# Attention to experts, taken by chunks: late routing in the last attention units, the last chunk inside the expert loop

## The chip, the cores and the metric

One core of one Trainium2 chip runs one program. The metric is the device time of one execution in microseconds (us); the median of several executions is compared, before and after.

## The reference

A net of two layers works on 2048 tokens of 128 features, with 32 batches of 64 context rows of 96 features. Cut to what matters (`_L0_ffn_ref` holds the gate that is moved here):

```python
def reference(x, ctx_768, ...):
    x = x + _L0_xattn_ref(_layernorm(x), ctx_768, ...)   # 8 heads of 128, all 2048 context rows as keys
    x = x + _L0_ffn_ref(_layernorm(x), ...)              # 16 routed experts and a shared one
    x = x + _L1_xattn_ref(_layernorm(x), ctx_768, ...)   # 16 heads of 8, 64 keys per batch
    x = x + _L1_ffn_ref(_layernorm(x), ...)              # ternary weights
    return x

def _gate(x, gate_w):
    scores = softmax(x @ gate_w.T)                  # 16 experts
    g = scores.reshape(T, 4, 4)
    _, gidx = top_k(g.max(axis=-1), 2)              # the 2 best of 4 groups
    ...
    _, indices = top_k(masked, 4)                   # the 4 best experts in them
    weights = take_along_axis(scores, indices, axis=1)
...
y = einsum('tei,eid,te->td', silu(h1) * h3, w2, c)  # c: a token's weight of each expert, else 0
z = silu(xt @ ws1) * (xt @ ws3) @ ws2
```

## The kernel before, in words

The order of every engine's instructions is written out by hand, one block per engine, and semaphores carry the dependences; nothing is reordered. Tokens go in 4 chunks of 512 (`NC`), a chunk is 4 tiles of 128 (`TC`), 16 tiles in all. Products in float32 accuracy are three matmuls of high and low parts (`mm3`, L1140 to L1142), so an operand `x` has an `x_hi` and an `x_lo`.

**First attention.** 32 units, one for each head and chunk (`pe_body`). A unit has 8 pairs of key blocks, counted by `s`: scores on TensorE (PE), two exps on ScalarE (ACT) for `p_hi` (L559) and `p_full` (L565), their difference `p_lo`, then the product with the context, called values here. `p_lo` is taken by GpSimd (POOL, L447) for pairs 0 and 1 and by VectorE (DVE, L862) for the others. After pair 7 ACT copies the bank to `o_sb`, PE makes the output head (L1316), and DVE adds it to the tokens (`add_head`, L868, L872). In the last head DVE also takes the layer norm's statistics of the chunk whose unit has just ended (`ln_stats`, L789 to L794), POOL its inverse root (a power over 128x4, L423), DVE the centred rows (`ln_scale`, L808).

**The passage.** After the last unit comes a serial piece: statistics and centred rows of the last chunk on DVE; memsets on POOL (`pick`, `coef2`, and `V1` of 128x4096, L477 to L482); on PE four rounds of the second attention's values (`values_rows`, L1331, eight matmuls each), the transposes of all four chunks (`ln_turn`, L1147, four each), 32 gate products (L1349, L1350); on ACT the copies of `V1` and of `xT_hi`; on DVE `xT_lo` (L823) and the routing of all 16 tiles in one go (L954 to L988) around one exp of ACT (L633). Two operations of the routing are made tile by tile (L978 and L982), all others over all tiles at once. Then PE makes `hidden(0)`, `hidden(1)`, four more values rounds and the 16 transposes of the coefficients (L1396).

**Expert loop.** 36 steps `u`, 9 for each chunk (8 pairs of experts and the shared one). In step `u` PE makes `hidden(u)` (6 matmuls), `coefs(u)` (one, L1372, spreads a pair's coefficients) and `moe_y(u-2)` (3 matmuls, which ask for `act_lo`). ACT makes the silu and `act_hi`; DVE `act_product` (L1001), `act_full` (L1004) and `act_lo` (L1008). After a chunk's ninth step DVE adds the result back (`add_back`, L1014) and begins the next layer norm. Second attention and ternary layer follow.

Of the kernel before, what the change touches and what calls it, by code (L numbers as in the profile page):

```python
# [5 lines left out]
P = 128  # L6
F32 = mybir.dt.float32
F32R = mybir.dt.float32r
# [5 lines left out]
def two_layer_xattn_ffn(nc: bass.Bass, t, out):  # L14
# [17 lines left out]
    W = 512  # L32
# [21 lines left out]
    with stack:  # L54
# [82 lines left out]
        o_sb = sba("o_sb", [C + 1, W])  # L137
        rden = sba("recip_den", [P, TC])
# [9 lines left out]
        p_lo = sba("p_lo", [P, 4, 2 * W], F32R)  # L148
        att.close()


        V1 = sb("V1", [P, B, D])

        act_hi = sb("act_hi", [P, 4, W], F32R)
        act_lo = sb("act_lo", [P, 4, W], F32R)
        act_f = sb("act_full", [P, 4, W])
# [5 lines left out]
        logit, prob = sb("logit", [P, TT, E]), sb("prob", [P, TT, E])  # L162
        tok_max, tok_sum, tok_inv = (sb(n, [P, TT]) for n in ("tok_max", "tok_sum", "tok_inv"))
        grp = sb("group_score", [P, TT, 4])
        beats, ties = sb("beats", [P, TT, 4, 4]), sb("ties", [P, TT, 4, 4])
        rank = sb("group_rank", [P, TT, 4])
        pick = sb("pickable", [P, TT, E + 4])
        top8 = sb("top8", [P, TT, 8])
        left = sb("left_over", [P, TT, E + 4])
        coef = sb("coef", [P, TT, E])  # L170
        coef_hi = sb("coef_hi", [P, TT, E], F32R)
        coef2 = sb("coef_split", [P, TT, P])
# [26 lines left out]
        def unit_rows(t):  # L199
# [21 lines left out]
        lg_done, sh_done, ex_done, coef_done, cT_done, cT_copied = sems(  # L221
            "route", "logits shifted exp coef coef_T coef_T_copied")
        h1_done, h3_done, cb_done, gate_done, a_done, ahi_done, alo_done, y_used, Y_copied = sems(
            "moe", "h1 h3 coef_bc silu act act_hi act_lo y Y_copied")
# [46 lines left out]
        U = NC * FT  # L271
        LN3_AT = FT + 5
# [14 lines left out]
        turned1 = spare[:, 0:W]  # L287
        A_full = spare[:, W:W + H0 * C].rearrange("p (h c) -> p h c", c=C)
# [9 lines left out]
        def values_bank(r):  # L298

            return 4 + r if r < 4 else 5 + (r - 4) % 3  # L300
# [6 lines left out]

        A_BANK = 2
# [7 lines left out]
        def ln_bank(k, n):  # L316

            return Q_BANK if k == 1 and n >= 2 else LN_BANK[k] + n
# [33 lines left out]
        def _(pool):  # L352
# [97 lines left out]
            def pool_body(h, weights=None, first=False, last=False):  # L450
                for qb in range(NC):
# [24 lines left out]
            inverse_root(2, NC - 1)  # L476
            pool.memset(pick[:, :, E:E + 1], -1.0)  # L477
# [1134 lines left out]
```

## Time and profile before

| | us |
|---|---|
| median of 3 runs (1223.33 to 1225.6) | 1224.59 |
| the profiled execution | 1222.77 |
| its span, first to last instruction | 1221.0 |
| PE busy in it | 1135.4 (93%) |
| DVE busy | 883.8 (72%) |
| ACT busy | 682.9 (56%) |
| POOL busy | 290.1 (24%) |

The profile is of one execution. Windows give for a stretch of time how long each engine was busy in it and at which share of full speed the throttle granted TensorE's clock. The timeline gives each instruction or run of equal instructions with its start, duration and, in brackets, how long the engine had been idle before and what it waited for. The chain of waits goes back from the last instruction to what released it. Mean times of a kind of instruction stand in groups by line and shape.

### The profile page before, as it was taken

Reading aid. Unit: us, or ns where it says so; the run is one execution under the profiler, and the core shown is the slowest. Engines: PE = TensorE matmul, PEld = TensorE weight load, DVE = VectorE, ACT = ScalarE, POOL = GpSimd, SP = SyncE. Lnnn points to the kernel's source line nnn. Section 1 sums busy time; section 2 is a strip of 40 time slices with the busy share of each in tenths; the row PEclk is TensorE's granted clock in tenths of the full one; section 3 lists DMA queues with packets and bytes.
Section 4 is the critical chain, followed back from the end, with each engine's and each line's share of the span. In section 5 each row is a group of like instructions: output and inputs, shape, how many; then the busy total and the mean of one; then the engine's idle time right before and its main releaser. Section 6 shows DMA issues by size and latency. Waiting matters only on the chain.

```text
span 1221.0 us, 15948 instructions
## 1 busy us (share of the span) xinstructions
PE 1135.4 (93%) x5356; PEld 847.5 (69%) x5356; DVE 883.8 (72%) x1537; ACT 682.9 (56%) x838; POOL 290.1 (24%) x192
## 2 busy tenths in 40 slices
PE   5999999999999999999999999999998699868767
PEld 4666677777777777777777777777776577645446
DVE  5777776677777777766667777777774678878878
ACT  3555555665655555556665555556555354455656
POOL 5432221331111111111221111111112100065531
PEclk9899999999999999999999999999999799988988
DMA  6000000000000000000000000000000000000001
GB/s 167 20 20 20 3 10 1 1 1 0 0 0 0 0 0 0 0 0 0 0 0 0 0 0 0 0 0 1 1 1 1 1 1 1 1 1 1 1 1 35
DMA packets 8973, 8.75 MB, mean 7 GB/s; under 512 B 3011, under 2 KB 7686, under 8 KB 8838
## 3 DMA queue, kind: packets, MB, share of 16 engines
q1 hardware_dynamic: 4758, 6.40, 1.7%
q10 hardware_dynamic: 4176, 1.84, 0.6%
q8 instruction: 23, 0.38, 0.1%
q14 instruction: 16, 0.13, 0.0%
HBM read 7.19 MB, written 1.05 MB: 7 GB/s over the span
## 4 chain that ended last, share of the span: by engine, by line
PE 81%; DVE 12%; ACT 2%; issue 2%; DMA 1%; POOL 1%; DVEq 0%; ACTq 0%
PE ps L1140 22%; PE ps L1142 21%; PE ps L1141 21%; PE ps L1168 10%; PE ps L1316 2%; DVE max_part L847 2%; DVE p_lo L862 2%; DVE gmax L1040 1%; DVE x_centred L808 1%; PE ps L1147 1%; DVE gsum L1047 1%; DMA ctxT<-in_ctxT_dram 1%; DVE tile_stats L789 1%; PE ps L1372 1%; PE ps L1174 1%
## 5 line engine op out<-in xcount | busy, mean ns | idle before, releaser
L559 ACT ACTIVATE p_hi<-ps 128x1024 fp32r<-128x1024 f32 x256 | 263.3, 1028 | 367.6 <-PE ps L1142 367.6
L847 DVE TENSOR_REDUCE max_part<-ps 128x1 f32<-128x512 f32 x512 | 337.3, 685 | 85.2 <-PE ps L1168 84.9
L447 POOL TENSOR_TENSOR p_lo<-p_full,p_hi 128x1024 fp32r<-128x1024 f32 x64 | 152.1, 2395 | 687.4 <-ACT p_full L565 687.4
L565 ACT ACTIVATE p_full<-ps 128x1024 f32<-128x1024 f32 x256 | 261.2, 1020 | 0.0
L862 DVE TENSOR_TENSOR p_lo<-p_full,p_hi 128x1024 fp32r<-128x1024 f32 x192 | 240.6, 1253 | 7.8 <-ACT p_full L565 6.8
L1168 PE MATMUL ps<-ctxT_hi,q_hi 96*128 96x512 f32 x512 | 206.8, 413 | 9.6 <-DVE max_part L847 9.1
L1140 PE MATMUL ps<-q_hi,ctxT_hi 100*128 100x512 f32 x512 | 206.1, 402 | 0.9 <-DVE q_hi L857 0.9
L1140 PE MATMUL ps<-p_hi,ctx_hi 128*97 128x512 f32 x512 | 204.4, 399 | 1.1 <-DVE p_lo L862 0.6
L1142 PE MATMUL ps<-q_hi,ctxT_lo 100*128 100x512 f32 x512 | 202.7, 396 | 0.0
L1142 PE MATMUL ps<-p_hi,ctx_lo 128*97 128x512 f32 x512 | 202.1, 395 | 0.0
L1141 PE MATMUL ps<-q_lo,ctxT_hi 100*128 100x512 f32 x512 | 202.1, 395 | 0.0
L1141 PE MATMUL ps<-p_lo,ctx_hi 128*97 128x512 f32 x512 | 201.4, 393 | 0.0
L1168 PEld LDWEIGHTS ps<-ctxT_hi,q_hi 96*128 96x128 f32 x512 | 97.2, 190 | 54.9 <-DVE max_part L847 31.6
L868 DVE RECIPROCAL recip_den<-ps 128x4 f32<-128x4 f32 x32 | 5.9, 184 | 167.6 <-PE ps L1316 167.6
L1140 PEld LDWEIGHTS ps<-q_hi,ctxT_hi 100*128 100x128 f32 x512 | 97.3, 190 | 23.5 <-DVE q_hi L857 1.2
L1141 PEld LDWEIGHTS ps<-q_lo,ctxT_hi 100*128 100x128 f32 x512 | 97.6, 191 | 22.0
L1142 PEld LDWEIGHTS ps<-q_hi,ctxT_lo 100*128 100x128 f32 x512 | 96.5, 189 | 22.5
L1140 PEld LDWEIGHTS ps<-p_hi,ctx_hi 128*97 128x97 f32 x512 | 83.7, 164 | 39.7 <-DVE p_lo L862 8.6
L1142 PEld LDWEIGHTS ps<-p_hi,ctx_lo 128*97 128x97 f32 x512 | 82.9, 162 | 35.7
L1141 PEld LDWEIGHTS ps<-p_lo,ctx_hi 128*97 128x97 f32 x512 | 84.0, 164 | 31.3
L423 POOL TENSOR_TENSOR row_scale<-row_var,powers 128x4 f32<-128x4 f32 x14 | 15.6, 1116 | 156.7 <-DVE row_var L794 156.6
L1008 DVE TENSOR_TENSOR act_lo<-act_full,act_hi 128x512 fp32r<-128x512 f32 x60 | 42.1, 704 | 8.8 <-ACT act_hi L520 8.1
(246 smaller groups left out, 1260.7 us busy)
## 6 DMA issues: line engine op xcount, KB each, us to landing
weight_stage<-in_w_dram SPq DMA_DIRECT2D x3, 576.0 KB, 3.5
x_tok<-in_x_dram ACTq DMA_DIRECT2D x4, 256.0 KB, 6.2
out_dram<-x_tok SPq DMA_DIRECT2D x4, 256.0 KB, 2.4
ctx_k<-in_ctx_dram ACTq DMA_DIRECT2D x1, 768.0 KB, 14.8
ctxT<-in_ctxT_dram SPq DMA_DIRECT2D x1, 768.0 KB, 9.3
wq0T<-in_wq_dram SPq DMA_DIRECT2D x1, 512.0 KB, 3.9
wo<-in_wo_dram SPq DMA_DIRECT2D x1, 512.0 KB, 11.2
wk0T<-in_wk_dram SPq DMA_DIRECT2D x1, 384.0 KB, 5.2
```

What stands on the lines that cost most here:

```text
L423: pool.tensor_tensor(row_scale[:, i], row_var[:, i], powers[:, 0, :], ALU.pow).then_inc(ln_root, 1)
L447: pool.tensor_tensor(p_lo[:, j % 4, :], p_f[:, j % 2, :], f32(p_hi[:, j % 4, :]), ALU.subtract).then_inc(pl_pool_done, 1)
L559: nc.scalar.activation(p_hi[:, j % 4, :], src, ACT.Exp, scale=SCORE0).then_inc(ph_done, 1)
L565: nc.scalar.activation(p_f[:, j % 2, :], src, ACT.Exp, scale=SCORE0).then_inc(pf_done, 1)
L847: nc.vector.reduce_max(mx_part[:, k // NC, k % NC:k % NC + 1], ps[:, max_bank(k, first), :], axis=AX).then_inc(mx_read, 1)
L862: nc.vector.tensor_tensor(p_lo[:, j % 4, :], p_f[:, j % 2, :], f32(p_hi[:, j % 4, :]), ALU.subtract).then_inc(pl_done, 1)
L1008: nc.vector.tensor_tensor(act_lo[:, u % 4, :], act_f[:, u % 4, :], f32(act_hi[:, u % 4, :]), ALU.subtract).then_inc(lo_done, 1)
L1140: mm(o, l_hi, r_hi, start=start, stop=False)
L1141: mm(o, l_hi, r_lo, start=False, stop=False)
L1142: return mm(o, l_lo, r_hi, start=False, stop=stop)
L1168: mm(ps[:, max_bank(k, first), :], q_hi[0:C, i % 2, qt * P:(qt + 1) * P], ctxT_hi[0:C, kc * W:(kc + 1) * W], start=True, stop=True).then_i ...
L1316: last = mm(y_tiles[:, k, 0:D + 1], o_sb[:, k * P:(k + 1) * P], b_h, start=True, stop=True)
```

## The change

The serial passage is taken apart.

- Units 29 to 31: PE turns the centred chunk of the unit before (`ln_turn(2, qb - 1)`) after pair 3, ACT and DVE make its `xT_hi` and `xT_lo` in the same unit.
- Unit 31, the last: PE makes the gate products of tiles 0 to 7 in pairs 0 and 1, those of chunk 2 after pair 5, and ahead of the values of pair 7 the coefficient transposes of chunks 0 and 1 and `hidden(0)`; then `hidden(1)`, two `coefs` and the output head, now in banks of their own. DVE routes tiles 0 to 7 in pairs 2 to 4 and chunk 2 after its last `p_lo`; ACT takes the two exps.
- Expert loop: the last chunk is turned at `u` = 4, gated at 6, and routed by DVE at 7 to 11, with its exp taken by POOL as a power of a tile of `math.e` (128x64); the values rounds stand at `u` = 7 to 10 and 15 to 18; coefficient transposes of chunk 2 at 2, of chunk 3 at 19. `V1` is cleared at `u` = 2 of POOL's loop, the other memsets in unit 28. `add_head` of the last unit stands after the first step's products on DVE.
- POOL takes every third `act_lo` (`u % 3 == 1`, 12 of 36; the last one stays with DVE). `inverse_root(3, n)` goes into POOL's loop.
- Banks and on-chip memory are laid out anew for it; `coef2` lies in `spare`. The queue of SyncE is as before.

```diff
+        ROUTED = ((0, 2), (2, 3), (3, 4))
+        LN2_LAST, GATES_LAST, COEF_LAST = 4, 6, 19
+        V_AT = (7, 8, 9, 10, 15, 16, 17, 18)
+        def low_by_pool(u):
+            return u % 3 == 1 and u < U - 1
...
                     if last and qb:
                         inverse_root(2, qb - 1)
+                    if last and qb == 0:
+                        for c in range(4):
+                            pool.memset(pick[:, :, E + c:E + c + 1], -1.0 - c)
+                        pool.memset(euler[:], math.e)
+                        pool.memset(coef2[:], 0.0).then_inc(route_zero, 1)
...
-            inverse_root(2, NC - 1)
-            pool.memset(pick[:, :, E:E + 1], -1.0)
...
-            pool.memset(coef2[:], 0.0)
-            pool.memset(V1[:], 0.0).then_inc(v_zero, 1)
+            for u in range(U):
+                if u == 2:
+                    inverse_root(2, NC - 1)
+                    pool.wait_ge(p_free, CREDIT + NI * PAIRS)
+                    pool.memset(V1[:], 0.0).then_inc(v_zero, 1)
+                if u == GATES_LAST + 1:
+                    pool.wait_ge(sh_done, 3)
+                    pool.tensor_tensor(prob[:, 0:TC, :], euler[:], logit[:, 0:TC, :], ALU.pow).then_inc(ex_done, 1)
+                if u >= LN3_AT + 1 and (u - LN3_AT - 1) % FT == 0:
+                    inverse_root(3, (u - LN3_AT - 1) // FT)
+                if low_by_pool(u):
+                    pool.wait_ge(ahi_done, u + 1)
+                    pool.tensor_tensor(act_lo[:, u % 4, :], act_f[:, u % 4, :], f32(act_hi[:, u % 4, :]),
+                                       ALU.subtract).then_inc(alo_pool_done, 1)
...
+                        if not more and s in (2, 6):
+                            route_exp(s // 6)
+                        if last and qb and s == LN_TURN:
+                            ln_high(2, qb - 1)
...
+            coefs_out(0)
+            coefs_out(1)
+            load_function(ACT.Silu)
+            act.wait_ge(pl_done, NI * (PAIRS - POOL_LOW))
             silu(0)
+            o_copy(NI - 1)
             silu(1)
...
+                        if last and qb and s == 4:
+                            ln_low(2, qb - 1)
+                        if not more and s == 2:
+                            route_logits(0)
+                        if not more and s == 3:
+                            route_groups(0)
+                        if not more and s == 4:
+                            route_top(0)
+                            route_coefs(0)
                         if len(MX_SLOTS) - 1 <= s < PAIRS - 1:
                             p_low(i, s + 1)
-                        if s == PAIRS - 1:
+                        if not more and s == PAIRS - 2:
+                            route_logits(1)
+                            route_groups(1)
+                            route_top(1)
+                            route_coefs(1)
+                        if s == PAIRS - 1 and more:
                             add_head(qb, i)
...
+                if u == 0:
+                    add_head(NC - 1, NI - 1, y_tiles=y_tiles_last)
-                if u:
+                if u and not low_by_pool(u - 1):
                     low(ahi_done, alo_done, u - 1)
+                if u == 1:
+                    dve.wait_ge(mx_read, NI * MXI)
+                    ln_stats(2, NC - 1)
+                if u == 3:
+                    ln_scale(2, NC - 1)
+                if u == LN2_LAST + 1:
+                    ln_low(2, NC - 1)
+                if u == GATES_LAST + 1:
+                    route_logits(2)
...
+            def coefs_turn(n):
+                pe.wait_ge(coef_done, max(n, 1))
+                for k in range(TC):
+                    last = nc.tensor.transpose(ps[:, coefs_bank(n), k * P:(k + 1) * P], coef2[:, n * TC + k, :], ident[:])
+                last.then_inc(cT_done, 1)
...
+                        if not more and s < 2:
+                            gates(4 * s, 4 * s + 4, 0, s == 1)
+                        if not more and s == PAIRS - 1:
+                            coefs_turn(0)
+                            coefs_turn(1)
...
+                            hidden(0)
...
+                if u == LN2_LAST:
+                    pe.wait_ge(cT_copied, 3)
+                    ln_turn(2, NC - 1)
+                if u == GATES_LAST:
+                    pe.wait_ge(ln_lo, 2 * NC)
+                    gates(3 * TC, 4 * TC, 2, True)
+                if u in V_AT:
...
+                    values_rows(V_AT.index(u))
+                if u == COEF_LAST:
+                    pe.wait_ge(v_copied, 8)
+                    coefs_turn(3)
```

The functions `route_logits`, `route_groups`, `route_top` and `route_coefs` hold the operations of the old routing, each over 8 tiles (group 0) or 4 (groups 1 and 2); `gates`, `hidden`, `coefs`, `moe_y` and `values_rows` are the old code under new names or in another place.

DVE's instructions from the last head's addition of unit 30 to that of unit 31 (`x_tok` the tokens, `tile_stats`, `mean_var`, `row_var` the layer norm's statistics, `p_lo` the low parts of the exps), before:

```order
L868 RECIPROCAL recip_den<-ps 128x4
L872 SCALAR_TENSOR_TENSOR x_tok<-ps,recip_den,x_tok 128x128 x4
L789 BN_STATS tile_stats<-x_tok 128x6 x4
L792 BN_AGGR mean_var<-tile_stats 128x2 x4
L794 TENSOR_SCALAR row_var<-mean_var 128x4
L862 TENSOR_TENSOR p_lo<-p_full,p_hi 128x1024 x2
L808 TENSOR_SCALAR x_centred<-x_tok,mean_var,row_scale 128x128 x4
L862 TENSOR_TENSOR p_lo<-p_full,p_hi 128x1024 x4
L868 RECIPROCAL recip_den<-ps 128x4
```

DVE in pair 4 of the same unit now (`pickable` to `spare`: top four experts and the coefficients, split in high and low part):

```order
L913 TENSOR_TENSOR p_lo<-p_full,p_hi 128x1024
L874 TENSOR_TENSOR xT_lo<-ps,xT_hi 128x512
L985 TENSOR_TENSOR pickable<-prob,group_rank 128x8x16
L990 MAX top<-pickable 128x8 x8
L992 COPY top<-pickable 128x8x4
L1000 MATCH_REPLACE left_over<-top,pickable 128x20 x8
L1002 TENSOR_SCALAR coef<-left_over 128x128
L1003 TENSOR_TENSOR coef<-coef,prob 128x128
L1004 CAST coef_hi<-coef 128x128
L1005 COPY spare<-coef_hi 128x8x16
L1006 TENSOR_TENSOR spare<-coef,coef_hi 128x8x16
L913 TENSOR_TENSOR p_lo<-p_full,p_hi 128x1024 x2
```

Between the `p_lo` of pairs 4 and 5 of this table there now stand an `xT_lo` and the last part of the routing of eight tiles.

PE from the last values of the attention (`ctx_lo`) on, before:

```order
L1142 MATMUL ps<-p_hi,ctx_lo 97x512
L1316 MATMUL ps<-B_h,o_sb 128x129 x4
L1331 MATMUL ps<-wv,ctxT 64x128 x32
L1147 MATMUL ps<-ident,x_centred 128x128 x16
L1349 MATMUL ps<-gate,xT_hi 128x32
L1350 MATMUL ps<-gate,xT_lo 128x32
```

and now, from the second half of `hidden(1)` to the first `moe_y`:

```order
L1237 MATMUL ps<-xT_hi,expert_weights 128x512
L1238 MATMUL ps<-xT_lo,expert_weights 128x512
L1239 MATMUL ps<-xT_hi,expert_weights 128x512
L1361 MATMUL ps<-coef_T,sel 128x512 x2
L1507 MATMUL ps<-B_h,o_sb 128x129 x4
L1237 MATMUL ps<-xT_hi,expert_weights 128x512
```

The output head is now followed by `hidden(2)`, and the values rounds (L1331), the turns and the gate products stand elsewhere.

POOL after the last unit (`V` is `V1`, the values of the second attention), before:

```order
L423 TENSOR_TENSOR row_scale<-row_var,powers 128x4 x2
L477 MEMSET pickable 128x16
L478 MEMSET pickable 128x16
L479 MEMSET pickable 128x16
L480 MEMSET pickable 128x16
L481 MEMSET coef_split 128x2048
L482 MEMSET V 128x4096
L423 TENSOR_TENSOR row_scale<-row_var,powers 128x4 x4
```

and now:

```order
L448 TENSOR_TENSOR row_scale<-row_var,powers 128x4
L518 TENSOR_TENSOR act_lo<-act_full,act_hi 128x512
L448 TENSOR_TENSOR row_scale<-row_var,powers 128x4
L510 MEMSET V 128x4096
L518 TENSOR_TENSOR act_lo<-act_full,act_hi 128x512
L513 TENSOR_TENSOR prob<-euler,logit 128x64
L518 TENSOR_TENSOR act_lo<-act_full,act_hi 128x512 x3
L448 TENSOR_TENSOR row_scale<-row_var,powers 128x4
```

The clearing of `V` stands between the `act_lo` of steps 1 and 4, and the power (L513) ahead of that of step 7.

## Rows read from the trace of the kernel before

**Rows 1.** Windows: start:end, length, busy of PE, PEld, DVE, ACT, POOL; clock, DMA, GB/s.

```profile
918.00:942.00 24.00, 22.20 (x99) 16.15 (x98) 12.25 (x24) 15.45 (x17) 6.67 (x3) 1.00 0.00 1
942.00:984.00 42.00, 29.26 (x222) 25.18 (x222) 25.89 (x96) 15.15 (x31) 6.40 (x7) 0.76 0.00 0
1020.00:1068.00 48.00, 44.22 (x193) 34.82 (x192) 42.25 (x87) 23.11 (x41) 2.02 (x2) 1.00 0.00 1
```

**Rows 2.** Chain of waits, 905 to 985: start, duration, engine and line.

```profile
945.95 1.01 POOL row_scale L423
...
948.90 3.46 POOL V L482
...
972.23 2.47 DVE left_over L982 x17
...
981.81 0.69 DVE act_product L1001
982.53 0.44 DVE act_full L1004
```

**Rows 3.** Timeline of PE, the passage: start, busy, line, operation, shapes, [idle before <- releaser].

```profile
941.80 1.16 PE L1316 MATMUL ps<-B_h,o_sb 97*128 97x129 f32 x8 [0.69 <-ACT o_sb L520]
944.40 3.71 PE L1331 MATMUL ps<-wv,ctxT 97*64 97x128 f32 x64 [1.44 <-DVE x_tok L872]
948.05 1.53 PE L1147 MATMUL ps<-ident,x_centred 128*128 128x128 f32 x12
...
969.25 3.72 PE L1331 MATMUL ps<-wv,ctxT 97*64 97x128 f32 x64
...
981.17 0.39 PE L1140 MATMUL ps<-xT_hi,expert_weights 128*128 128x512 f32 x1
```

**Rows 4.** Windows, the clock in the passage.

```profile
952.00:953.00 1.00, 0.00 (x0) 0.00 (x0) 1.00 (x4) 0.60 (x2) 0.35 (x1) 0.60 0.00 0
957.00:964.00 7.00, 6.97 (x33) 7.00 (x34) 1.68 (x3) 0.63 (x2) 0.00 (x0) 0.50 0.01 2
969.00:970.00 1.00, 1.00 (x15) 0.75 (x16) 0.90 (x4) 0.00 (x0) 0.00 (x0) 0.87 0.00 0
```

**Rows 5.** Timeline of PE, waits in the last unit and in the loop.

```profile
921.99 0.45 PE L1140 MATMUL ps<-p_hi,ctx_hi 128*97 128x512 f32 x1 [0.50 <-POOL p_lo L447]
...
939.52 0.44 PE L1140 MATMUL ps<-p_hi,ctx_hi 128*97 128x512 f32 x1 [0.61 <-DVE p_lo L862]
...
983.87 0.51 PE L1140 MATMUL ps<-act_hi,expert_weights 128*128 128x512 f32 x1 [0.72 <-DVE act_lo L1008]
...
1018.33 0.50 PE L1140 MATMUL ps<-act_hi,expert_weights 128*128 128x512 f32 x1 [1.34 <-DVE act_lo L1008]
```

**Rows 6.** Timeline of DVE, last unit and passage.

```profile
920.13 0.18 DVE L868 RECIPROCAL recip_den<-ps 128x4 f32<-128x4 f32 x1 [4.62 <-PE ps L1316]
...
928.13 1.11 DVE L808 TENSOR_SCALAR x_centred<-x_tok,mean_var,row_scale 128x128 f32<-128x128 f32 x4
...
943.22 1.13 DVE L872 SCALAR_TENSOR_TENSOR x_tok<-ps,recip_den,x_tok 128x128 f32<-128x128 f32 x4
...
947.00 6.00 DVE L808 TENSOR_SCALAR x_centred<-x_tok,mean_var,row_scale 128x128 f32<-128x128 f32 x4 [1.13 <-POOL row_scale L423]
...
964.05 0.69 DVE L954 TENSOR_REDUCE logit<-ps 128x256 f32<-128x512 f32 x1 [5.37 <-PE ps L1350]
...
970.19 0.42 DVE L973 TENSOR_TENSOR pickable<-prob,group_rank 128x256 f32<-128x256 f32 x1
...
976.05 0.42 DVE L988 TENSOR_TENSOR coef_split<-coef,coef_hi 128x256 f32<-128x256 f32 x1
```

**Rows 7.** Groups by line and shape: count, busy, mean ns, idle before and releaser.

```profile
L433 POOL TENSOR_TENSOR gate<-weight_stage,gate 128x16 fp32r<-128x16 f32 x1 | 0.2, 219 | 0.1
L493 POOL TENSOR_TENSOR xT_lo<-y_T,xT_hi 128x512 fp32r<-128x512 f32 x4 | 5.6, 1392 | 9.5 <-ACT xT_hi L520 9.5
L1008 DVE TENSOR_TENSOR act_lo<-act_full,act_hi 128x512 fp32r<-128x512 f32 x36 | 24.7, 685 | 0.1
```

More of the change, by code:

```diff
@@ L994, in moe_act @@
                 dve.wait_ge(h3_done, u + 1)
+                if u >= 4 and low_by_pool(u - 4):
+                    dve.wait_ge(*low_moe(u - 4))
                 if f == FT - 1:
@@ new lines, in coefs, with moe_y @@
+            def coefs(u):
+                n, f = divmod(u, FT)
+                if f == FT - 1:
+                    return
+                c = n * (FT - 1) + f
+                if c >= 2:
+                    pe.wait_ge(a_done, (c - 2) // (FT - 1) * FT + (c - 2) % (FT - 1) + 1)
+                mm(ps[:, 4 + c % 2, :], sel[:, f, :], chunk(cT, n), start=True, stop=True).then_inc(cb_done, 1)
+            def moe_y(u):
+                n, f = divmod(u, FT)
+                pe.wait_ge(*low_moe(u))
+                if u == 0:
+                    pe.wait_ge(mx_read, NI * MXI)
+                if u == FT:
+                    pe.wait_ge(v_copied, 4)
+                if u == 2 * FT:
+                    pe.wait_ge(cT_copied, NC)
+                if f == 0 and n >= 2:
+                    pe.wait_ge(x_ready, n - 1)
+                feat = slice(f * D, (f + 1) * D)
+                mm3(ps[:, 6 + n % 2, :], w2_hi[:, feat], w2_lo[:, feat], act_hi[:, u % 4, :], act_lo[:, u % 4, :],
+                    start=f == 0, stop=f == FT - 1).then_inc(y_used, 1)
@@ new lines, in turn_back, with values_rows @@
+            def turn_back(copied, n, b):
+                pe.wait_ge(copied, n + 1)
+                turn(lambda j: yT[:, (n * TC + j) * P:(n * TC + j + 1) * P], b).then_inc(yT_turned, 1)
+            def values_rows(r):
+                if r:
+                    pe.wait_ge(v_copied, r)
+                for b in range(4):
+                    keys = slice((4 * r + b) * M, (4 * r + b + 1) * M)
+                    for half in range(2):
+                        last = mm(ps[half * M:(half + 1) * M, values_bank(r), b * D:(b + 1) * D], ctxT[0:C + 1, keys], wv1[:],
+                                  start=True, stop=True)
+                last.then_inc(v_done, 1)
@@ new lines, in gates @@
+            def gates(t0, t1, g, last_part):
+                for i in range(t0, t1):
+                    tok = slice(i * P, (i + 1) * P)
+                    at = ROUTE_COLS[g] + 2 * (i - ROUTED[g][0] * TC) * E
+                    mm(ps[:, Q_BANK, at:at + 2 * E], xT_hi[:, tok], gate[:], start=True, stop=False)
+                    last = mm(ps[:, Q_BANK, at:at + 2 * E], xT_lo[:, tok], gate[:], start=False, stop=True)
+                if last_part:
+                    last.then_inc(lg_done, 1)
@@ L1310, in pe_body @@
                             project((qb + 2) % NC, i + 2)
+                    if not more:
+                        hidden(1)
+                        pe.wait_ge(cT_copied, 2)
+                        coefs(0)
+                        coefs(1)
+                        pe.wait_ge(sh_done, 2)
                     pe.wait_ge(o_copied, i + 1)
```

300 lines of the change are left out of this document (152 added, 148 removed).

## The prediction

> **What bounds the kernel now.** I began with the page's busy shares and slices: TensorE (PE) is busy 93% of the span, and the one dip in the middle of its slices, beside a dip of the granted clock, is the passage from the first attention to the experts. The table of windows prices it: in the last unit PE works 22.20 of 24.00 us and VectorE (DVE) only 12.25; in the 42.00 us after it PE has 29.26 at a mean granted clock of 0.76; in the steady expert loop PE works 44.22 of 48.00 and DVE 42.25, so both are nearly full there [rows 1]. The chain of waits then shows who holds the end in the passage: not PE, but memsets and the routing operations of DVE one after the other [rows 2]. PE's timeline gives the borders: the last product of attention ends 0.69 before its output head starts at 941.80, so at 941.1, and the first expert product that needs the second step's bank starts at 981.17 [rows 3]. The passage is therefore 40.1 us, in which PE does 8 value rounds, 16 feature transposes, 32 gate products, 16 coefficient transposes and two hidden layers.
>
> The clock takes part in it. PE stands still from 949.6 (end of the twelve transposes) to 953.06, when the transposes go on, and the granted clock is 0.60 in the last microsecond of that, 0.50 (the 1.2 GHz level) in 957 to 964 and on its way up at 969 [rows 3, 4].
>
> **What the change removes.** The whole passage, 40.1 us.
>
> **What comes back on PE**, at full clock: an expert product is 44.22/193 = 0.23 us [rows 1]; twelve transposes take 1.53, so four take 0.5; four value rounds take 3.71; the output head 1.16 [rows 3]; 33 gate products take 6.97 at half clock [rows 4], so 0.107 each at the full one.
> - Inside the last three units: 3 turns 1.5, 24 gate products 2.6, 8 coefficient transposes 1.0, hidden(0) with six products 1.4: 6.5. In the last unit PE already waits 0.50 for POOL and 0.61 for DVE [rows 5], and 1.1 of the work falls into these: 5.4.
> - Between the last values and the loop: hidden(1) 1.4, two coefficient products 0.5, output head 1.2: 3.1.
> - In the loop: 8 value rounds 7.4, one turn 0.5, 8 gate products 0.9, 8 coefficient transposes 1.0: 9.8.
>
> Together 18.3, so 40.1 - 18.3 = 21.8 are left.
>
> **Waits that go.** The first expert step's 0.72 (nothing serial is ahead of it any more) and one of the three waits of 1.34 to 1.35 at which DVE adds a chunk back: the first stands at 1018.33, where value rounds now give PE work [rows 5]. Three of the twelve act_lo that move to POOL, of steps 13, 22 and 31, lie where DVE is behind after an add-back, and each frees 0.69 of DVE [rows 7]; I count 0.6 for each of the other two waits. Sum 0.72 + 1.34 + 1.2 = 3.2, gained.
>
> **Waits that come.** These are the terms that the trace does not show, so each has bounds.
> - *values(6) of the last unit.* DVE now routes eight tiles between its p_lo. Sixteen tiles took from 964.05 to 976.47, of which 256-element operations are 0.42 [rows 6] and the per-tile ones 2.47 for sixteen and one copy [rows 2]. Halving the per-element parts and keeping the issue of some twenty operations, I estimate 8.1 for eight tiles and 6.0 for four. With 8.1 and one ln_low (0.69, by the equal subtraction in [rows 7]), p_lo(6) is ready at 941.5, against PE's 940.1: 1.4. Bounds 0 and 2.8 (as much again).
> - *moe_y(0).* DVE's work of the last unit is 12.25 [rows 1] from 920.13 [rows 6]; plus 8.1 + 6.0 + 0.8, with 1.6 for starts and waits, it ends at 948.9. Then a step's products (0.69 + 0.44) [rows 2], the last head's 0.18 + 1.13 [rows 6], the next step's products and a subtraction: 953.7 with pitches. PE is there at 941.1 + 4.4 (without the two turns in earlier units) + 1.4 + 3.1 + 1.6 = 951.6. Wait 2.1, bounds 0 and 5.
> - *The last turn (u=4).* POOL clears V1 (128x4096) for 3.5 us [rows 2] ahead of ln_scale on DVE. In the passage x_centred began at 947.00 and took 6.00 instead of 1.11, ending just after that memset [rows 2, 6]. DVE's statistics end at about 955.4, the root 1.0 later, and then the memset holds ln_scale till about 959.9; x_centred's 1.11 behind it makes PE wait 1.5; bounds 0 and 3.5. The Trainium skill, "SBUF — State Buffer", in "SBUF: two separate sides", says that VectorE and GpSimd share a port pair that is locked for a whole instruction by whichever starts first, the other being blocked. The trace agrees with that (6.00 against 1.11); by a shared bandwidth instead, the term would shrink to about nothing and the gain rise by 1.5.
> - *hidden(12), hidden(13).* Groups, top and coefs of the last chunk (5 of the 6.0 us) go to DVE in three steps, whose free DVE time is (48.00 - 42.25)/21 = 0.3 each [rows 1], and 0.9 for each step with a value round: 1.3, bounds 0 and 3.
> - *Units 29 and 30*: a turn and an ln_low of 0.69 [rows 7] more in each, ahead of the next unit's maxima: 0.2 each, 0.4; bounds 0 and 1.4.
>
> Sum 6.7 lost.
>
> **The pow.** The last chunk's exp is no longer ACT's but a power on POOL over 128x64. The nearest rows: the power over 128x4 takes 1.01 [rows 2], a product over 128x16 0.22, a subtraction over 128x512 1.39 [rows 7]. If the 1.0 is all fixed, 128x64 costs 1.0; if each column costs the same, (1.01 - 0.22)/4 x 64 + 0.22 = 12.9. Neither end is shown; a gain is excluded, since the exp that it replaces stands on no waiting engine. act_lo(7) stands behind it on POOL, and by the order PE asks for that about 2.2, nearly a step (48.00/21 = 2.3 [rows 1]), after a power of no length would release it. Both ends rest on one row and lie far apart, so I take their middle by ratio, 3.6: 1.4 beyond the slack, and 0.6 more as the delayed subtraction meets DVE's own; 2.0 of wait. The range keeps 0 and 10.8.
>
> **Hidden at no cost:** ScalarE's (ACT's) copies and exps of the two earlier groups (it is busy 15.45 of 24.00 in the last unit [rows 1]); the memsets that move to unit 28 on POOL, which does 6.67 of 24.00 there; inverse_root(3) moves into the loop, and nobody asks before the second attention. If ACT's cover goes, the copy of the coefficients holds the first coefficient product, by less than 1 us with 8.5 of 24 free. SP's queue keeps its order.
>
> **Sum.** 21.8 + 3.2 - 6.7 - 2.0 = 16.3 us. The profiled execution is 1222.77 with a span of 1221.0, so 1206.5; the median of the runs is 1224.59, 1.8 above it, and there the forecast is **1208.3**.
>
> **The rivals.**
> - *A: the power is per column, about 13 us.* Then moe_y(7) waits 10.8 rather than 2.0, the gain is 7.5, and a PE idle for so long comes back at half clock: after 3.5 idle 957 to 964 shows 0.50 [rows 3, 4]. Time 1217 (1220 with the clock). For: a plain product over 128x16 takes 0.22 [rows 7], so an instruction as such has little fixed time. Against: a fixed start of the power's own routine explains the 1.0 as well. [...]
> - *B: the clock falls at the entry.* PE waits 2.1 and then 1.5 within 10 us. Before, a wait of 1.34 left it at 1.00 [rows 1, 5], and 3.5 of idle halved it [rows 3, 4]. If the fall comes, it costs half of its length, which I put at 7 to 13 us, below the 16 that it lasted before (953 to 969): 3.5 to 6.5, so 1212 to 1215.
> - *C: slower.* POOL's act_lo takes 1.39 against DVE's 0.69 [rows 7], and the two lock each other out: up to 0.69 more, 0.1 to start. POOL is then late in a step by 1.39 + 0.69 + 0.1 - 0.5 (slack by the order of a 2.3 us step, an estimate) = 1.7; over 12 steps 20.3, which is 4 more than the gain: 1228.6. It decides from about 1.4 per step on. Against: the power and V1 apart, POOL is nearly idle in the loop (2.02 of 48.00 [rows 1]), and PE asks for act_lo a whole step after act_hi.
> - *D: routing does not fit.* If DVE's routing is so late that the passage is only moved to moe_y(0) (8 instead of 2.1), the gain is 10.4, with a clock fall 5: 1214 to 1219.
>
> **How the numbers follow.** Forecast 0.60 (1200 to 1213 by itself: all new waits and the power's at zero give 1199.6, halfway to all upper bounds, whose sum is 15.7 for 6.7, gives 1212.8); A 0.20; B 0.10; D 0.06; C 0.04. The range reaches from 1200.0 to 1219.0: it takes in the forecast, B, D and A without the clock, and leaves out C, A's end and a part below. Measurement can tell 0.2%, 2.4 us, from no change. Faster: all but C and the far end of A and D: 0.92; same 0.04; slower 0.04.
>
> **What would show it.** Right: PE busy from values(7) to the loop without a gap over 3 us, clock 1.00 throughout; waits of 1 to 3 us at values(6), moe_y(0) and the last turn, 1.0 to 1.5 where x_centred stands beside V's memset; a power of 2 to 6 us on POOL; the two act_hi to act_lo pairs under 2 us. Wrong: a power of over 8 us and a wait at moe_y(7) of its size (A); clock 0.5 in the first steps (B); waits on act_lo of POOL at every third step (C); DVE routing after 952 (D).

## The result, and the profile after

| | before | after |
|---|---|---|
| median, us (5 runs each) | 1224.59 | 1217.78 |
| the profiled execution's span, us | 1221.0 | 1215.8 |

The ratio is 0.9941, with a 95% interval of 0.9930 to 0.9952: 6.8 us faster, where 16.3 were forecast. The time lies in the range given, but the gain falls well short of the forecast.

The timeline of TensorE (PE) in the changed kernel, all waits of over 0.4 us from the last unit to the end of the expert loop, but one of 0.69 for the last copy (columns as in [rows 3]):

```profile
943.57 0.71 PE L1237 MATMUL ps<-p_hi,ctx_hi 128*97 128x512 f32 x1 [1.96 <-DVE p_lo L913]
956.43 0.50 PE L1237 MATMUL ps<-act_hi,expert_weights 128*128 128x512 f32 x1 [1.74 <-DVE act_lo L1088]
963.18 0.63 PE L1244 MATMUL ps<-ident,x_centred 128*128 128x128 f32 x4 [0.71 <-DVE x_centred L859]
973.71 1.62 PE L1389 MATMUL ps<-wv,ctxT 97*64 97x128 f32 x16 [1.95 <-DVE logit L958]
985.57 0.79 PE L1237 MATMUL ps<-act_hi,expert_weights 128*128 128x512 f32 x1 [4.06 <-POOL act_lo L518]
995.96 0.47 PE L1237 MATMUL ps<-act_hi,expert_weights 128*128 128x512 f32 x1 [0.49 <-ACT V L556]
...
1036.17 0.50 PE L1237 MATMUL ps<-act_hi,expert_weights 128*128 128x512 f32 x1 [0.73 <-DVE act_lo L1088]
...
1058.38 0.50 PE L1237 MATMUL ps<-act_hi,expert_weights 128*128 128x512 f32 x1 [0.73 <-DVE act_lo L1088]
1062.59 0.50 PE L1237 MATMUL ps<-act_hi,expert_weights 128*128 128x512 f32 x1 [1.16 <-POOL act_lo L518]
```

The first three were forecast: the values of pair 6 (1.96 for 1.4), moe_y(0) (1.74 for 2.1), the last turn (0.71 for 1.5). The fourth, ahead of the first values round, was in no term. The fifth is the power's: 4.06 for 2.0. The waits of 1.34 after the add-backs [rows 5] are gone at the first and 0.73 at the other two, as counted (0.6 less each).

The windows that answer to [rows 1, 4]: stretches behind three of these waits, and the loop after them.

```profile
943.50:947.00 3.50, 3.44 (x11) 2.53 (x12) 2.94 (x11) 0.26 (x1) 0.00 (x0) 0.53 0.00 0
951.00:957.00 6.00, 4.26 (x23) 3.30 (x22) 4.73 (x14) 2.46 (x4) 0.48 (x1) 1.00 0.00 0
973.00:978.00 5.00, 4.29 (x23) 3.42 (x24) 0.59 (x3) 1.04 (x3) 4.26 (x1) 0.66 0.00 0
983.00:988.00 5.00, 2.44 (x11) 1.69 (x13) 3.01 (x11) 0.00 (x0) 2.51 (x2) 0.64 0.00 0
988.00:993.00 5.00, 5.00 (x30) 3.76 (x28) 1.08 (x2) 1.87 (x4) 0.00 (x0) 0.68 0.02 3
991.00:1064.00 73.00, 69.60 (x356) 53.41 (x354) 55.63 (x128) 36.20 (x69) 14.63 (x12) 1.00 0.00 1
```

The granted clock is near its lower level (0.50) after three of the five: behind the waits of 1.96, 1.95 and 4.06. Microsecond by microsecond it reads 0.50, 0.50, 0.50, 0.88 from 943.57; 0.71, 0.50, 0.50, 0.58 from 973.71; five times 0.50 and 0.69 from 985.57. The microseconds short of full speed add up to 1.6, 1.7 and 2.8: 6.1 us, more than any single wait.

The timeline of GpSimd (POOL) shows the power and what stands behind it:

```profile
958.86 3.53 POOL L510 MEMSET V<- 128x4096 f32 x1
966.22 1.30 POOL L518 TENSOR_TENSOR act_lo<-act_full,act_hi 128x512 fp32r<-128x512 f32 x1 [3.84 <-ACT act_hi L556]
973.74 10.55 POOL L513 TENSOR_TENSOR prob<-euler,logit 128x64 f32<-128x64 f32 x1 [6.21 <-DVE logit L958]
984.25 1.26 POOL L518 TENSOR_TENSOR act_lo<-act_full,act_hi 128x512 fp32r<-128x512 f32 x1
```

The power over 128x64 takes 10.55 us, against 1.01 over 128x4 [rows 2]: a line through the two gives (10.55 - 1.01)/60 = 0.16 us per column and 0.4 fixed. No third width was run that could test the line.

### The profile page after: what moved, and what is told of

Same layout as the page of the kernel before. It is cut to its first block, busy times and chain, and to the rows that moved or that the text cites. A ratio compares the mean times of both kernels' runs of the same rounds, so it can differ in the third digit from the quotient of the medians.

```text
span 1215.8 us, 16010 instructions
## 1 busy us (share of the span) xinstructions
PE 1138.1 (94%) x5356; PEld 845.1 (70%) x5356; DVE 878.6 (72%) x1565; ACT 681.8 (56%) x840; POOL 315.4 (26%) x206
## 4 chain that ended last, share of the span: by engine, by line
PE 80%; DVE 13%; ACT 2%; issue 2%; POOL 2%; DMA 1%; DVEq 0%; ACTq 0%; POOLq 0%
PE ps L1237 21%; PE ps L1239 20%; PE ps L1238 20%; PE ps L1265 10%; PE ps L1507 2%; DVE max_part L898 2%; DVE p_lo L913 2%; DVE gmax L1137 1%; PE ps L1244 1%; DVE gsum L1144 1%; DVE x_centred L859 1%; POOL prob L513 1%; DVE tile_stats L840 1%; DMA ctxT<-in_ctxT_dram 1%; PE ps L1271 1%
## 5 line engine op out<-in xcount | busy, mean ns | idle before, releaser
L645 ACT ACTIVATE act_gate<-ps 128x512 f32<-128x512 f32 x36 | 21.5, 598 | 58.0 <-PE ps L1239 57.9
L1088 DVE TENSOR_TENSOR act_lo<-act_full,act_hi 128x512 fp32r<-128x512 f32 x48 | 33.5, 700 | 9.9 <-ACT act_hi L556 9.4
```

The costliest lines, as they stand in the source:

```text
L645: nc.scalar.activation(act_g[:, u % 2, :], ps[:, u % 2, :], ACT.Silu).then_inc(gate_done, 1)
L1088: nc.vector.tensor_tensor(act_lo[:, u % 4, :], act_f[:, u % 4, :], f32(act_hi[:, u % 4, :]), ALU.subtract).then_inc(lo_done, 1)
```

## The experiments

All are edits to the changed kernel, compared with the kernel before in the same session. That kernel's median was 1224.59 in the session of the change, 1223.43 in that of e1 to e4, 1223.83 in that of e5 to e8 and 1224.32 in that of e9 to e12, so I compare gains and not times. To compare the traces I use one mark, the last chunk's turn at the loop's end (transposes of `x_centred` with a wait of 0.36, at 1076.21 before and at 1070.72 after), counted from the end of unit 27 (DVE's reciprocal of its output head, at 833.52 before and at 834.43 after), ahead of every edit. A trace is one execution; the gain is of medians. They differ by up to 1.4 us.

| run | ratio to before, interval | gain over before, medians, us | end of unit 27 to the mark, us |
|---|---|---|---|
| before | | | 242.69 |
| the change | 0.9941 (0.9930 to 0.9952) | 6.8 | 236.29 |
| e1 logits first | 0.9926 (0.9909 to 0.9942) | 8.9 | 232.34 |
| e2 act_lo(7) on DVE | 0.9904 (0.9888 to 0.9921) | 10.7 | 232.20 |
| e3 coefs behind pair 6 | 0.9939 (0.9922 to 0.9957) | 6.4 | 235.75 |
| e4 filler | 0.9942 (0.9925 to 0.9959) | 6.0 | 235.50 |
| e5 exp on ACT | 0.9910 (0.9894 to 0.9927) | 11.4 | 230.72 |
| e6 V1 early | 0.9979 (0.9969 to 0.9989) | 2.8 | 239.35 |
| e7 no act_lo on POOL | 0.9925 (0.9908 to 0.9941) | 10.0 | 232.03 |
| e8 four edits | 0.9897 (0.9880 to 0.9913) | 12.1 | 229.96 |
| e9 three edits | 0.9869 (0.9853 to 0.9886) | 17.0 | 226.13 |
| e10 three, exp on ACT | 0.9860 (0.9843 to 0.9876) | 17.6 | 225.09 |
| e11 routing later | 0.9884 (0.9868 to 0.9901) | 14.2 | 228.40 |

My theory after the result (1): three waits, each with the half clock behind it, ate the gain. Rivals: the power alone did (2), or the clock fell by itself (3).

**e1, the unforeseen wait.**

```diff
             for u in range(U + 1):
+                if u == GATES_LAST + 1:
+                    route_logits(2)
                 if u < U:
                     moe_act(u)
```

> Edit to the changed kernel: VectorE takes the logits of the last chunk (route_logits(2)) ahead of the products of step 7 rather than behind them and the subtraction of step 6. In the changed kernel TensorE waits 1.95 us at the first values round (973.71) for these logits, whose gate products ended at about 969.3. Theory 1 (three separate waits, each followed by a stretch at the half clock, ate the gain): the 1.95 go and with them the half clock of 973.7 to 977.3 (1.8 us); the power on GpSimd begins at about 970.3 instead of 973.74, so the wait of 4.06 at moe_y(7) shrinks to under 1.5 and most of its half clock goes as well: 6 to 9 us faster than the changed kernel (1217.8), about 1210. Theory 2 (the power alone, at its 10.55 us, is the cause): it only begins some 3.4 us earlier, so the wait at moe_y(7) shrinks from 4.06 to under 1.5 but the wait ahead of it is of no weight: 3 to 4 us faster, about 1214. Theory 3 (the clock falls by itself, whatever TensorE waits for): 2 to 5 us faster with the half clock still seen near 975.

Measured: 1214.51; the gain is 2.1 more than the change's by the medians, whose intervals overlap, and 3.9 more by the trace. The wait of 1.95 is gone, so it was VectorE's (DVE) order: the logits stood behind the products of step 7, whose silu came only at 970.8, while the gate products had ended at about 969.3. But the wait at moe_y(7) did not shrink:

```profile
943.69 0.45 PE L1237 MATMUL ps<-p_hi,ctx_hi 128*97 128x512 f32 x1 [1.97 <-DVE p_lo L913]
955.30 0.50 PE L1237 MATMUL ps<-act_hi,expert_weights 128*128 128x512 f32 x1 [1.94 <-DVE act_lo L1088]
...
981.82 0.80 PE L1237 MATMUL ps<-act_hi,expert_weights 128*128 128x512 f32 x1 [4.36 <-POOL act_lo L518]
```

The power starts 3.7 earlier (969.99), but PE, no longer held at the values round, comes that much earlier too. The expectation of 6 to 9 missed this; the 3 to 4 of theory 2 are near what came, though not for its reason. Near 975 the clock now reads 1.00 (973 to 978), against theory 3. Two falls of the clock also differ: behind the first wait (1.97) it stayed at 1.00, where the changed kernel shows 0.53, and behind the second (1.94, for 1.74) it fell (windows of e1):

```profile
943.50:947.00 3.50, 3.31 (x19) 2.72 (x20) 2.97 (x11) 1.48 (x4) 0.00 (x0) 1.00 0.00 0
957.00:963.00 6.00, 6.00 (x23) 4.72 (x22) 4.58 (x10) 2.72 (x5) 4.25 (x2) 0.75 0.00 0
```

**e2, the power's cost.**

```diff
-            return u % 3 == 1 and u < U - 1
+            return u % 3 == 1 and u != 7 and u < U - 1
```

> Edit to the changed kernel: act_lo of step 7, which stands behind the power on GpSimd, is VectorE's again. Theory 1: the wait of 4.06 at moe_y(7) and its half clock (985.6 to 990.9, 2.7 us) go; VectorE now meets the power's end (984.3) in route_groups(2), about 1 us late, and the wait of 1.95 with its half clock stays: 5 to 6 us faster than the changed kernel, about 1212.5. Theory 2 (the power is the whole cause): about 9 us faster, 1209. A rival in which VectorE inherits the whole wait (it stands in route_groups while TensorE asks for its products): within 1.5 us of the changed kernel.

Measured: 1212.74; the gain is 3.9 more than the change's by the medians and 4.1 by the trace: nearest to theory 1 (5 to 6), far from theory 2 (9) and from the rival (within 1.5). DVE now meets the power in `route_groups(2)`, and waits of 1.67 and 1.59 at moe_y(9) and moe_y(11) take the place of 4.06; the clock stays at 1.00 behind them. The wait of 1.95 is still there, but in this execution the clock stayed at 1.00 behind it too (windows of e2):

```profile
973.00:978.00 5.00, 3.32 (x25) 2.46 (x25) 2.10 (x6) 1.26 (x4) 3.29 (x1) 1.00 0.00 0
```

That shows what a fall costs PE: from the first values round until PE is ready for moe_y(7) it takes 6.1 us here (974.68 to 980.77) and 7.8 in the changed kernel (973.71 to 981.51), 1.7 more, just what the clock was short there. In the changed kernel it is hidden, since moe_y(7) waits for POOL anyway: without the fall that wait would be 5.8 for 4.06.

**e3 and e4, the last unit.** e3 puts `route_coefs(0)` behind the p_lo of pair 6; e4 fills the wait with products that nobody reads.

```diff
                             route_top(0)
-                            route_coefs(0)
                         if len(MX_SLOTS) - 1 <= s < PAIRS - 1:
                             p_low(i, s + 1)
+                        if not more and s == 5:
+                            route_coefs(0)
```

```diff
+                        if not more and s == 6:
+                            for _ in range(8):
+                                mm(ps[:, MX_BANK + 1, :], sel[:, 0, :], chunk(xT_hi, 0), start=True, stop=True)
                         pe.wait_ge(ph_done, g + 1)
```

> Edit to the changed kernel: in the last unit route_coefs(0) (2.6 us of VectorE) stands behind the p_lo of pair 6 instead of ahead of it. Theory 1: the wait of 1.96 at the values of pair 6 (943.57) goes and so does the half clock behind it (943.6 to 947.3); the coefficient transposes then wait under 1 us. TensorE ends the attention about 2.5 us earlier, but VectorE's work up to the first act_lo is unchanged, so the wait of 1.74 at moe_y(0) grows to 3 or more: net 0.5 to 1.5 us faster than the changed kernel, or nothing if that longer wait halves the clock at the start of the loop. If VectorE did not set the entry (TensorE alone did), the whole 2.5 to 3 us would be kept.

> Edit to the changed kernel: eight products of 128x512 into a free bank (their result is never read) ahead of the values of pair 6 in the last unit, so that TensorE works through the 1.96 us in which it stood idle. Theory 1 (the half clock of 943.6 to 946.9 follows TensorE's idleness): the granted clock stays at 1.00 there, the transposes of the coefficients are done 1.5 to 1.8 us earlier; since VectorE sets the entry to the loop, the time falls by 0 to 1. Theory 3 (the clock falls for another reason, by the kind of products or by the whole chip's load): the half clock stays where it was and the time is the changed kernel's or up to 0.5 longer.

Measured: 1217.02 and 1217.44, both within the uncertainty of the change. The timeline of PE in e3 shows where its 3 us (the head's product at 948.80 for 952.02) went:

```profile
951.68 0.50 PE L1238 MATMUL ps<-xT_hi,expert_weights 128*128 128x512 f32 x1 [1.05 <-DVE act_full L1085]
...
954.85 0.50 PE L1238 MATMUL ps<-act_hi,expert_weights 128*128 128x512 f32 x1 [1.96 <-DVE act_lo L1089]
```

PE is at the entry of the loop earlier and waits there for DVE's products. In e4 the same stretch that ran at 0.53 is worked through at full clock (windows of e4):

```profile
943.50:947.00 3.50, 3.50 (x21) 2.77 (x20) 2.90 (x12) 1.89 (x4) 0.00 (x0) 1.00 0.00 0
```

By itself that doesn't show that the half clock follows PE's idleness, since e1 has the wait and no fall. Over all profiles it fits: the clock fell here in 5 of the 7 executions that have this wait, and in none of the 6 that don't.

At the entry the fall does cost time. Counted from the end of unit 27, moe_y(0) starts at 122.0 in the changed kernel and at 120.7 in e3 and e4, and at 120.7 also in e1 and e12, which have the wait of 1.97 or 1.98 but no fall behind it; in e2, where the fall is the longest, it starts at 123.3. So the wait alone costs nothing there, as DVE sets the entry (it comes at 119.1 in e11, which takes routing away from DVE there), and the half clock behind it 1.3. In the totals of e3 and e4 that gain is lost again: e3's longer wait at the entry has the half clock behind it (1.7 short of full speed), in e4 the fall after the power is longer (3.3 for 2.8).

**e5, the exp on ScalarE (ACT).**

```diff
-                    pool.wait_ge(sh_done, 3)
-                    pool.tensor_tensor(prob[:, 0:TC, :], euler[:], logit[:, 0:TC, :], ALU.pow).then_inc(ex_done, 1)
...
+                if u == GATES_LAST + 2:
+                    route_exp(2)
```

> Edit to the changed kernel: the exp of the last chunk is ScalarE's (an activation after silu(8), with its two table loads) instead of GpSimd's power of 10.55 us. If the power is what makes moe_y(7) wait: the 4.06 us and the half clock behind (2.7) go, two table loads of 1.28 each come into ScalarE's step and delay act_hi(7) and silu(9) by 1 to 2 us: 5 us faster than the changed kernel (1217.8), 1212 to 1214. If it is the place of the exp and not its length (VectorE late by then anyway): within 1.5 us of the changed kernel. The wait of 1.95 at the first values round stays in both.

Measured: 1212.39; the gain is 4.6 more than the change's by the medians and 5.6 by the trace. The wait of 4.06 is gone; one of 1.23 at the second values round (its bank's copy stands behind ACT's table loads) is what it costs:

```profile
980.06 1.09 PE L1390 MATMUL ps<-wv,ctxT 97*64 97x128 f32 x16 [1.23 <-ACT V L555]
```

e2 and e5 take the power out of PE's way by different means. Its price in the changed kernel, 4.06 of wait and 2.8 of clock, is 6.9, where the forecast had 2.0; less the new waits it leaves 3.6 for e2 (1.67 and 1.59) and 5.6 for e5 (1.23), near the 4.1 and 5.6 of the traces.

**e6, V1 early.**

```diff
+                if u == 0:
+                    pool.wait_ge(p_free, CREDIT + NI * PAIRS)
+                    pool.memset(V1[:], 0.0).then_inc(v_zero, 1)
                 if u == 2:
                     inverse_root(2, NC - 1)
-                    pool.wait_ge(p_free, CREDIT + NI * PAIRS)
-                    pool.memset(V1[:], 0.0).then_inc(v_zero, 1)
```

> Edit to the changed kernel: GpSimd clears V1 at step 0 of its loop, as soon as the attention's buffers are free (950.2), and no longer behind the last chunk's inverse root. If the memset holds ln_scale (x_centred took 1.79 beside it instead of 1.11 and began 1.5 us behind its root): the wait of 0.71 at the last turn goes, 0.5 to 0.8 us faster. Rival: the memset now holds VectorE's operations at the entry (950 to 954), where VectorE sets the pace: 0 to 2 us slower than the changed kernel.

Measured: 1221.06; the gain is 4.0 less than the change's by the medians and 3.1 less by the trace, more than even the rival had. The memset now runs from 950.39 for 3.52, and DVE's timeline shows what it meets:

```profile
950.24 0.20 DVE L1005 CAST coef_hi<-coef 128x64 fp32r<-128x64 f32 x1
950.47 3.49 DVE L1006 COPY spare<-coef_hi 128x64 f32<-128x64 f32 x1
950.58 3.38 DVE L1007 TENSOR_TENSOR spare<-coef,coef_hi 128x64 f32<-128x64 f32 x1
950.72 3.25 DVE L1082 TENSOR_TENSOR act_product<-act_gate,ps 128x512 f32<-128x512 f32 x1
954.02 0.69 DVE L1085 TENSOR_TENSOR act_full<-act_product,ps 128x512 f32<-128x512 f32 x1
```

A copy of 0.20 us ends only with the memset, and the rest of the queue with it; PE then waits 0.99 and 1.98 at the entry, and the clock is 0.50 in 957 to 963.

**e7, no act_lo on POOL.** The rule of e2 returns `False` for every step.

> Edit to the changed kernel: every act_lo is VectorE's again, none GpSimd's (the power stays on GpSimd). As in the run that moved only step 7's, the wait of 4.06 and its half clock go (that run: 1212.7). By the forecast's account each of the steps 13, 22 and 31 then waits 0.6 longer and the entry, where VectorE is the last to be ready, by 0.7 for step 1: 2 to 3 us slower than that run, 1214.5 to 1216. By the rival in which GpSimd's act_lo comes late at every third step, it would be faster than that run instead: below 1212.

Measured: 1213.8, 0.7 less gain than e2 by the medians, whose intervals overlap, and 0.2 more by the trace: the two are not told apart, and the 2 to 3 expected did not come. The waits after the add-backs are back at 1.34 and 1.32 and moe_y(1) waits 0.34, so in the waits POOL's share helps by what the forecast gave it (0.6 each); but e2's 1.67 and 1.59 have gone and one of 1.00 stands in their place. The rival in which POOL's act_lo are late at every third step is out: it needed a run faster than e2, and the changed kernel has no such waits but behind the power and at the last pair (1.16, where DVE's act_lo cost 1.09 before).

**e8 and e9, the edits together.** e8: e1, e2, e3 and e6, with groups, top and coefs of the last chunk a step later (10, 11, 12). e9: the same without e6.

> Four edits to the changed kernel together: logits of the last chunk ahead of the products of step 7, act_lo(7) on VectorE, groups, top and coefs of the last chunk one step later (10, 11, 12) so that VectorE does not stand waiting for the power, route_coefs(0) behind the p_lo of pair 6, and V1 cleared at step 0. If the waits are separate, their gains add: 3.3 (first run) + 5.0 (second) + 0.8 (third) + 0.7, less what of the second and the first is the same: 7 to 10 us faster than the changed kernel, 1208 to 1211. If VectorE, which still has all the routing to do, is the bound behind them: 1211 to 1213, with waits of 1 to 2 us on VectorE's act_lo in steps 9 to 12.

> The run of four edits without its early clearing of V1, which by itself cost 3.3 us: logits of the last chunk first, act_lo(7) on VectorE, groups, top and coefs a step later, route_coefs(0) behind the p_lo of pair 6. If V1's place is what ate the sum in that run (1211.8; waits of 4.09 and 1.86 at the entry with the half clock behind them): 1207 to 1209, with the entry of the third run (waits of about 1.0 and 2.0). If VectorE's routing is the bound whatever the place of V1: 1210.5 to 1212.

Measured: 1211.76 and 1207.37. e8's gains did not add as expected, e9's came to what was expected. Their difference (4.9 by the medians, 3.8 by the traces) is V1's place again: in e8 the memset catches a 128x16 comparison of chunk 2's routing (0.18 us otherwise) for 3.21, and PE waits 4.09 at the entry. Without it the trace gains 10.2 over the change, for 3.9, 4.1 and 0.5 of e1, e2 and e3 alone; what is over these was not tested apart (e2's waits of 1.67 and 1.59 are gone, with the last chunk's routing a step later).

**e10, the exp on ACT with the edits of e1 and e3.** The exp stands behind `moe_high(6)` in step 7.

> The exp of the last chunk on ScalarE (in step 7, behind act_hi(6)), the logits first and route_coefs(0) behind the p_lo of pair 6; act_lo(7) stays on GpSimd, groups at step 9. If the power's length costs only what the wait and the half clock behind it show, this gives the run with ScalarE's exp (1212.4) less the first values round's wait and half clock (3.3) and less the entry (0.8): 1208 to 1209. If ScalarE's two table loads (1.28 each) now hold act_hi and silu of steps 7 and 8, as they held V's copy by 1.23 before: 1209.5 to 1211.

Measured: 1206.7, 1.4% under the kernel before; the shortest median, but by its interval not told apart from e9, and a little under what was expected (1208 to 1209). Its windows over the same passage:

```profile
922.00:950.00 28.00, 27.57 (x141) 21.46 (x141) 23.92 (x97) 17.84 (x24) 6.24 (x3) 1.00 0.00 1
950.00:957.00 7.00, 3.98 (x22) 2.75 (x21) 6.72 (x25) 1.75 (x3) 1.31 (x2) 1.00 0.00 0
957.00:973.00 16.00, 15.29 (x83) 12.00 (x82) 13.34 (x24) 9.15 (x15) 5.76 (x3) 1.00 0.01 2
973.00:991.00 18.00, 17.11 (x108) 12.65 (x107) 13.51 (x43) 10.54 (x22) 2.59 (x2) 1.00 0.00 1
```

In this execution the clock never falls, and from 957 on PE is nearly full. That is in part luck: the wait of 1.98 at the entry halves the clock in e9 and not here, and over the whole span this execution was granted 0.986, the other three of e10 0.982 or 0.983. What is left is the entry: 3 of 7 us idle in 950 to 957, with DVE at 6.72.

**e11, routing of chunk 2 later.** e9, and `route_top(1)`, `route_coefs(1)` moved behind the statistics of step 1, their transposes to step 3.

> The run of three edits and, besides, top and coefs of chunk 2 (2.3 us of VectorE ahead of the first expert products) moved into step 1 behind the first act_lo and the statistics, with their transposes a step later. If VectorE's routing sets the entry to the loop (act_product(0) began at 950.2 right behind coefs of chunk 2, its inputs being there at 948.3): moe_y(0) comes 1.5 to 2 us earlier; part of it comes back as a wait at the last turn, so 0.5 to 2 us faster than the run of three edits. If TensorE or the head's addition sets it: no difference.

Measured: 1210.16, 2.8 slower than e9, where 0.5 to 2 faster was expected. The entry came 1.2 earlier as expected (moe_y(0) at 953.89 for 955.12; counted from unit 27, 1.6). But the moved routing now lies beside V1's memset (956.33 to 959.84), which catches it on DVE:

```profile
955.90 0.17 DVE L992 COPY top<-pickable 128x16 f32<-128x16 f32 x1
...
956.83 3.06 DVE L1002 TENSOR_SCALAR coef<-left_over 128x64 f32<-128x64 f32 x1
959.93 0.23 DVE L1003 TENSOR_TENSOR coef<-coef,prob 128x64 f32<-128x64 f32 x1
```

and PE waits 3.71 for the coefficients at their transposes. A version with both changes, V1 cleared where DVE holds none of these operations, wasn't tried.

**e12, values rounds twice.** Each round's eight products are made a second time, at the same place.

> The changed kernel with each values round made twice (the second eight products write the same again). In the changed kernel a step with a round takes 3.55 us and one without 2.33, so a round costs 1.22 and not the 0.93 of four rounds in a row. If the 0.29 are the change between two kinds of products (paid once for each place): a step of u = 15 to 18 takes 4.45. If the products themselves are slower here: 4.77.

Measured (one run): the steps with a round take 4.44 (1013.33 to 1017.77 to 1022.20, starts of moe_y). In the changed kernel the same step, around one round, reads:

```profile
1006.38 0.40 PE L1239 MATMUL ps<-act_hi,expert_weights 128*128 128x512 f32 x1
1006.71 1.09 PE L1389 MATMUL ps<-wv,ctxT 97*64 97x128 f32 x16
1007.73 0.50 PE L1237 MATMUL ps<-xT_hi,expert_weights 128*128 128x512 f32 x1
1008.07 0.39 PE L1238 MATMUL ps<-xT_lo,expert_weights 128*128 128x512 f32 x1
```

The second round costs 0.89, the first 1.22, as expected if the extra is paid for the change: 0.3 once for each place. At the change to the other kind of product and back 0.2 of it can be seen (0.33 from 1006.38 to 1006.71 and 0.34 from 1007.73 to 1008.07, where the products follow at 0.23).

## Why the prediction missed

Three steps failed: the power's term (2.0, from a length of 3.6), the list of waits that come, which lacked one, and the clock, for which the sum charged nothing. A fourth, the price of a values round, was too small. The removed 40.1 us and the rest of the work put back on PE hold as far as the sum below closes. The profile of after stands 0.9 later than that of before at the end of unit 27, ahead of every edit, so its mark shows 6.4 of gain for the 16.3 forecast. The difference of 9.9, in the forecast's own steps:

- **The eight values rounds** were priced at 0.93 each, from four in a row [rows 3]; alone between expert products each costs 1.22 (e12). 8 x 0.3 = 2.3.
- **The power.** Its length was taken as the middle of 1.0 and 12.9; it is 10.55, near the upper end, so the reading per column was the nearer one and the middle by ratio was the mistake. The slack was mis-sized the other way: 2.2 in the forecast, but PE was ready for moe_y(7) only at 981.5, and with 1.3 for act_lo(7) itself that leaves 6.5 after the power's start, since two values rounds and 1.7 of half clock lie on the way. The wait is 4.06 for 2.0, and the half clock behind it 2.8: 6.9 in all, 4.9 more than forecast (e2, e5).
- **A wait that no term had**: the values rounds use the bank in which the last chunk's logits lie, so the change adds a wait for `route_logits(2)`, and that stands on DVE behind the products of step 7. I listed the three steps with groups, top and coefs but not what is queued ahead of the logits in step 7. 1.95 and 1.7 of half clock: 3.7 of PE's time. What counts behind it is that the power starts that much late: in e1 it starts 3.7 earlier, and moe_y(7) comes 3.7 earlier with about the same wait (981.82 for 985.57).
- **values(6)**: 1.96 for 1.4, with 1.6 of half clock behind it: 2.2. Of this PE gets back what it would have waited at the entry: what counts there is the half clock, 1.3 (e3, e4 against e1, e12).
- On the other side: moe_y(0) 0.4 less, the turn 0.8 less, hidden(12) and (13) nothing for 1.3 (but 0.49 at V's copy), units 29 and 30 with their turns at 0.8 together for 1.4. Sum 2.6 less.

2.3 + 4.9 + 3.7 + 2.2 - 2.6 = 10.5 for 9.9; the rest is not told apart.

**The rivals.** A gave 1217 and the time is 1217.8, but its account was another: 10.8 of wait at moe_y(7), which is 4.06 and 2.8 of clock. That the time came out near A's is chance. The rest comes from the wait for the logits and the values rounds, which no rival had, and from B, which I had placed at the entry alone and given a tenth: the clock fell, in the profiled execution not there (1.00 in 951 to 957) but at three other places. The step that failed for it is the reading of [rows 4, 5]: waits of 1.34 left the clock alone and 3.5 halved it, and I charged nothing for waits between the two. C is out (the changed kernel's waits, e7). D did not come: DVE had routed chunk 2 at 950.6.

## What to carry over

A wait can have two prices: its length, and the half clock that came behind most waits of nearly 2 us here; when serial work is spread into a full loop, add both for every new wait, and ask for each engine what is queued ahead of the instruction that is waited for. Where an unknown cost lies between a fixed and a per-element reading that far apart (1.0 and 12.9), the middle is no estimate: give each end its own chance, or run the operation at the width that is asked for. Here it lay near the per-element end. An early, cheap-looking memset on GpSimd belongs where VectorE has no copy or tensor-scalar operation to make.

## What the runs showed of the hardware

**The clock.** Over the twelve profiles from the change on (the e8 run left out, where a wait of 1.86 follows one of 4.09 at once), PE's waits at these places fall into groups. After waits of up to 1.74 the granted clock stayed at 1.00. After waits of 1.94 to 1.98 it fell in 17 of 22 and not in 5: the same wait of 1.98 at the entry halves it in e9 (0.78 in 957 to 963) and leaves it in e10. After 3.7 and more it always fell. Behind one such fall the clock is 1.4 to 3.4 us short of full speed, and the 1.7 behind the first values round make PE ready for moe_y(7) 1.7 later (e2). So near 2 us the length of the wait alone doesn't tell, and a forecast should give the fall a share.

**GpSimd and VectorE.** The memset of V1 stops VectorE's copy (3.49 for 0.20), tensor-scalar operations (3.06 for 0.20, 3.21 for 0.18) and `x_centred`, until it ends. It does not stop a subtraction of two operands (timeline of DVE in the changed kernel, memset from 958.86 to 962.39):

```profile
960.64 0.68 DVE L1088 TENSOR_TENSOR act_lo<-act_full,act_hi 128x512 fp32r<-128x512 f32 x1
961.24 1.79 DVE L859 TENSOR_SCALAR x_centred<-x_tok,mean_var,row_scale 128x128 f32<-128x128 f32 x4
...
984.79 0.81 DVE L968 TENSOR_TENSOR prob<-prob,tok_inv 128x64 f32<-128x64 f32 x1
```

whereas POOL's act_lo (984.25 to 985.51), which reads two operands itself, holds a product of two operands (0.81 for 0.22). The Trainium skill, "SBUF — State Buffer", in "SBUF: two separate sides", makes this difference: a VectorE operation with two inputs in SBUF, the on-chip memory, is locked out only by a GpSimd operation that reads. These rows agree. The forecast used the lock for the last turn alone; e6, e8 and e11 show that it catches what of that kind stands beside it, holding VectorE for 3.1 to 3.5 us each time.
